# Attention's by-key stage in pairs of steps, in a one-core early-fusion transformer block

## The chip, the cores and the metric

The kernel runs on one core of one Trainium2 chip, as one launch. The metric is the device time in microseconds (us), as the median of several runs. TensorE is called PE below, VectorE DVE, ScalarE ACT, GpSimd POOL, SyncE SP; TensorE's weight loads have a row of their own, PEld.

## The reference

32 images and 32 texts go through an embedding and one transformer block of width 192. Cut to what matters:

```python
h = concat([conv_16x16(pixels) + pos, round_clip(table[x_txt]) / 1024], axis=1)   # 25 + 128 = 153 tokens
n = layernorm(h)
q, k, v = n @ Wq.T + bq, n @ Wk.T + bk, n @ Wv.T + bv                              # 12 heads of 16
scores = einsum('bhid,bhjd->bhij', q, k) / 4 + chebyshev_bias(alphas)
h = h + einsum('bhij,bhjd->bhid', softmax(scores), v)
n = layernorm(h)
h = h + expert(n, shared) + sum over the best 2 of 3 routed experts
# expert(x) = (silu(x @ gate) * (x @ up)) @ down, inner width 384
```

All inputs and the output are fp32. The kernel keeps that precision by splitting operands into high and low parts; queries and keys are stacks of bf16 parts.

## The kernel before, in words

The 32 batch rows are worked in 8 groups of 4 (NB = 4, so 4 x 153 = 612 tokens). Every engine's program is written out by hand, group after group, in `group(g)` of each engine's block; semaphores (`Count`) join them. There is no scheduler: the order in the file is the order on the engine.

A group goes through these stages on PE: scores by query (only for each query's maximum, `txt_by_query`, `img_by_query`); values; scores by key, probabilities and contexts (**the by-key stage**, the one that the change touches); gate and up projections of four experts (`gate_up`, 24 of them), between which PE turns the next group's tokens and projects its queries and keys. The down projections of group g - 1 (`down`, 20 units of three matmuls) are spread over group g's first stages.

The by-key stage has 12 steps s. Step s is batch row b = s // 3 and four heads (t = s % 3). A step has four blocks on PE:

- `txt_by_key` (line 1088): four bf16 matmuls, keys of 128 text tokens by 153 queries, 128 output columns of the array. The first three heads go to one PSUM bank, the fourth to the next; each has its semaphore (`s2_a` after the third). ACT turns the first three into probabilities with `exps_a` (line 532).
- `img_by_key` (line 1053): four bf16 matmuls of 32 output columns each, side by side in the array, for the image keys. They lie in the bank of the fourth text head, and ACT turns both with `exps_b` (line 538).
- `context_img` (line 1102): one fp32 matmul (two passes in the trace) of 128 columns. It starts the step's context in a bank of `PV_BANK` = [5, 2], taken in turn, so it waits until DVE has copied the context of step s - 2 out (`pv_copied`).
- `context_txt` (line 1109): four fp32 matmuls of 32 columns (eight passes), which add the text values. `pv_done` follows.

DVE empties each context bank with `copy_ctx` (lines 753 and 754). When a batch row's three contexts are there, PE turns them (`turn_ctx`, line 1119), DVE normalises them and adds them to the residual (`add_ctx`, lines 760 to 768), takes mean and variance (686, 691), POOL makes the inverse deviation (`inv_std`, 445 and 448), DVE normalises (`norm`, 699 and 701), PE turns the result (`turn_x2`, 1004 and 1005), ACT and DVE split it (`high_x` 495, `split_x` 709 and 710). These pieces, and others of the next group, are hung on steps by the table `among(s)`; `SLOT` = [1, 3, 5, 10] names the steps after whose text scores a unit of `down` (line 1176) is run, which DVE adds with `combine` (line 835).

PE runs one step behind itself: text scores of s, image context of s - 1, image scores of s, text context of s - 1; a piece that `among(s)` names comes one step later on PE. DVE, in step s: the unit of that step, the copy of step s - 1, the pieces of `among(s)`. So PE's image context in step s needs the copy that DVE makes in its own step s - 2. Two probability buffers (`prob`) take turns.

```python
        def among(s):
            return {0: [("quant", 1)], 1: [("quant", 2)], 2: [("stat", 0), ("stat", 1)], 3: [("stat", 2), ("stat", 3)],
                    4: [("ctx", 0)], 5: [("stat", 4)], 6: [("norm2", 0)] + [("mv", t) for t in range(T)],
                    7: [("x2", 0), ("ctx", 1)], 8: [("norm1", 0)],
                    9: [("norm2", 1), ("norm1", 1)], 10: [("ctx", 2)], 11: [("x2", 1)],
                    12: [("norm2", 2), ("unit", E * T - 2), ("unit", E * T - 1), ("ctx", 3)]}.get(s, [])
```

Of the kernel before, what the change touches and what calls it, by code (L numbers as in the profile page):

```python
# [13 lines left out]
P = 128  # L14
# [52 lines left out]
def build(nc, a):  # L67
    ctx = ExitStack()
    with ctx:
# [55 lines left out]
        prob = [flat[:, i * 5 * S:(i + 1) * 5 * S] for i in range(2)]  # L125
        CT0 = EC // 2 * TOK - NB * QUADS * P
        ctxt = flat[:, CT0:CT0 + NB * QUADS * P].rearrange("p (b t c) -> p b t c", b=NB, t=QUADS)
# [4 lines left out]
        sg = sb("sg", [P, 2, WIDEST])  # L132
        rt = sb("rt", [P, 8, T, 3])
# [78 lines left out]
        NORMED_EARLY = 2  # L212

# [277 lines left out]
        def _(act):  # L491
# [35 lines left out]
            def exps_a(g, s):  # L527

                s2_a.wait(act, g, s + 1)
                if s >= 2:  # L530
                    pv_done.wait(act, g, s - 1)
                nc.scalar.activation(prob[s % 2][:, 0:3 * S], ps[:, 3 * (s % 2), 0:3 * S], ACT.Exp, scale=0.25  # L532
                                     ).then_inc(exp_a.handle, 1)

            def exps_b(g, s):

                s2_b.wait(act, g, s + 1)
                nc.scalar.activation(prob[s % 2][:, 3 * S:5 * S], ps[:, 3 * (s % 2) + 1, 0:2 * S], ACT.Exp, scale=0.25  # L538
                                     ).then_inc(exp_b.handle, 1)
# [64 lines left out]
            def group(g, first=False, left=1):  # L604
# [13 lines left out]
                for s in range(NB * QUADS + 2):  # L618
                    if s < NB * QUADS:
                        exps_a(g, s)  # L620
                    for what, t in among(s - 1):
                        if what == "x2":
                            high_x(g, t, x2t_done, x2_high, x2t, x2_cols, X2_BANK[t])
                    if s < NB * QUADS:
                        exps_b(g, s)
# [31 lines left out]
        def _(dve):  # L657
# [92 lines left out]
            def copy_ctx(g, s):  # L750
                b, t, bank = s // QUADS, s % QUADS, PV_BANK[s % 2]
                pv_done.wait(dve, g, s + 1)
                v.tensor_copy(ctxt[:, b, t], ps[:, bank, 0:TXT])
                v.tensor_copy(ctxi[:, t, IMG * b:IMG * (b + 1)], ps[:, bank, TXT:S]).then_inc(pv_copied.handle, 1)  # L754
# [144 lines left out]
            def group(g, first=False, left=1):  # L899
# [76 lines left out]
        def _(pe):  # L976
# [119 lines left out]

            def context_img(g, s):
# [304 lines left out]
```

## Time and profile before

| | |
|---|---|
| median of 3 runs | 778.51 us (776.08, 778.51, 778.70) |
| profiled execution, its own time | 777.87 us |
| its span, first to last instruction | 776.1 us |
| mean granted TensorE clock | 0.99 |
| PE busy (matmuls) | 743.9 us, 96% |
| DVE / ACT / POOL busy | 494.6 / 314.2 / 129.6 us |
| one by-key stage, group 3 (331.63 to 351.66 us) | 20.03 us |

The profiled execution lies 1.8 us around its span and 0.6 us under the median. Times within the trace are from the span's start. A matmul's own time holds its way through the array, and matmuls overlap, so a block's cost on PE is read from one block's start to the next one's, not from its duration.

### The profile page before, as it was taken

The page shows a single profiled execution, that of the slowest core. Times are in us where ns is not written, and L with a number is a line of the kernel's source. Part 1 is how long each engine was busy: PE and PEld are TensorE (multiplying, and loading weights), DVE is VectorE, ACT ScalarE, POOL GpSimd, SP SyncE. Part 2 cuts the span into 40 slices and gives each one's busy share as a digit, 9 for nine tenths or more (in the row PEclk, how much of TensorE's full clock was granted, in tenths as well). Part 3 has the DMA queues.
Part 4 walks back from the last instruction along what each step waited for, and adds up shares of the span by engine and source line. Part 5 has one row for each costly group of instructions (what it writes and reads, how often), then busy time and mean ns, then how long its engine had stood idle before and what let it go on. Part 6 is the DMA issues. An engine that isn't in the chain of part 4 may idle for free.

```text
span 776.1 us, 17159 instructions
## 1 busy us (share of the span) xinstructions
PE 743.9 (96%) x6580; PEld 655.1 (84%) x6580; DVE 494.6 (64%) x1495; ACT 314.2 (40%) x720; POOL 129.6 (17%) x178
## 2 busy tenths in 40 slices
PE   3888999999999999999999999999999999999998
PEld 1765799879998899879998799878998699987987
DVE  6556854778376863879367773868547783748433
ACT  2416552264423563155522553145522644235320
POOL 2234120311121220310202110301203102101000
PEclk9998999999999999999999999999999999999999
DMA  7880032100500022000401004000221005000000
GB/s 232 213 272 8 2 90 64 30 22 5 153 16 15 26 64 90 23 8 26 127 27 29 25 22 134 22 9 26 89 65 26 23 5 153 1 5 27 1 1 24
DMA packets 37933, 42.68 MB, mean 55 GB/s; under 512 B 9288, under 2 KB 34968, under 8 KB 37662
## 3 DMA queue, kind: packets, MB, share of 16 engines
q1 hardware_dynamic: 35403, 37.46, 16.5%
q0 software_dynamic: 1536, 3.15, 1.4%
q10 hardware_dynamic: 912, 0.98, 0.6%
q8 instruction: 52, 0.85, 0.5%
q14 instruction: 30, 0.24, 0.1%
HBM read 13.25 MB, written 4.73 MB: 23 GB/s over the span
## 4 chain that ended last, share of the span: by engine, by line
PE 82%; DVE 9%; DMA 3%; issue 2%; ACT 1%; POOL 1%; ACTq 1%; SPq 0%; DVEq 0%; POOLq 0%
PE ps L987 42%; PE ps L1176 19%; PE ps L1088 3%; PE ps L1045 3%; PE ps L1102 3%; PE ps L1053 3%; PE ps L1109 2%; PE ps L1004 2%; PE ps L1119 1%; DVE stats L686 1%; DVE h L768 1%; DVE ctx_n L762 1%; DMA k_stack<-qk_parts 1%; PE ps L1005 1%; PE ps L1036 1%
## 5 line engine op out<-in xcount | busy, mean ns | idle before, releaser
L987 PE MATMUL ps<-x2t,w_hi 128*128 128x256 f32 (+3 forms) x1200 | 290.9, 309 | 0.0
L987 PE MATMUL ps<-x2t,w_lo 128*128 128x256 f32 (+3 forms) x800 | 232.1, 303 | 0.0
L987 PEld LDWEIGHTS ps<-x2t,w_hi 128*128 128x128 f32 (+1 forms) x1200 | 201.5, 184 | 4.3 <-issue 0.3
L1176 PE MATMUL ps<-w_down,hid 128*128 128x192 f32 (+1 forms) x960 | 183.5, 334 | 1.9 <-DVE h L830 1.9
L819 DVE TENSOR_TENSOR hid<-sg,ps 128x256 f32<-128x256 f32 (+1 forms) x192 | 90.9, 473 | 138.1 <-PE ps L987 116.7
L1176 PEld LDWEIGHTS ps<-w_down,hid 128*128 128x128 f32 (+1 forms) x960 | 154.0, 187 | 6.7 <-DVE h L830 2.2
L987 PEld LDWEIGHTS ps<-x2t,w_lo 128*128 128x128 f32 (+1 forms) x800 | 147.0, 184 | 2.4 <-issue 0.5
L563 ACT ACTIVATE sg<-ps 128x256 f32<-128x256 f32 (+1 forms) x192 | 81.5, 425 | 124.3 <-PE ps L987 121.8
L735 DVE TENSOR_REDUCE mx<-ps 128x4 f32<-128x612 f32 x96 | 73.6, 785 | 9.4 <-PE ps L1045 9.4
L835 DVE SCALAR_TENSOR_TENSOR h<-ps,rt,h 128x192 f32<-128x192 f32 (+1 forms) x120 | 49.9, 416 | 35.2 <-PE ps L1176 32.7
L532 ACT ACTIVATE hid<-ps 128x459 f32<-128x459 f32 x96 | 53.2, 554 | 31.6 <-PE ps L1088 22.3
L431 POOL DMA_INDIRECT tok<-in_table,token_ids x32 | 31.2, 975 | 187.6 <-issue 177.7
L538 ACT ACTIVATE hid<-ps 128x306 f32<-128x306 f32 x96 | 41.0, 427 | 43.6 <-PE ps L1053 40.4
L454 POOL TENSOR_TENSOR qk_parts<-qk_rest,qk_parts 128x306 bf16<-128x306 f32 x48 | 35.1, 755 | 103.2 <-ACT qk_parts L525 103.2
L445 POOL TENSOR_TENSOR var_eps<-mv,eps 128x1 f32<-128x1 f32 (+2 forms) x40 | 7.8, 196 | 252.4 <-DVE mv L691 252.4
L1102 PE MATMUL ps<-hid,v_img 128*128 128x153 f32 x192 | 46.4, 324 | 2.7 <-DVE ctxi L754 2.7
L1088 PE MATMUL ps<-q_stack,k_stack 128*128 128x153 bf16 x384 | 43.2, 236 | 3.8 <-DMA q_stack<-neg_max_scratch 3.8
L1088 PEld LDWEIGHTS ps<-q_stack,k_stack 128*128 128x128 bf16 x384 | 24.8, 99 | 25.0 <-issue 17.9
L1045 PE MATMUL ps<-k_stack,q_stack 126*128 126x153 bf16 x384 | 40.9, 233 | 3.6 <-DVE mx L735 2.8
L1109 PE MATMUL ps<-hid,v_txt 128*32 128x153 f32 x768 | 42.5, 297 | 0.0
L1045 PEld LDWEIGHTS ps<-k_stack,q_stack 126*128 126x128 bf16 x384 | 30.2, 99 | 11.1 <-DVE mx L735 5.3
L987 PE MATMUL ps<-x1t,w_hi 128*128 128x306 f32 x144 | 37.2, 323 | 1.2 <-DVE x1t L710 1.0
(125 smaller groups left out, 965.6 us busy)
## 6 DMA issues: line engine op xcount, KB each, us to landing
q_stack<-qk_parts SPq DMA_DIRECT2D x48, 160.0 KB, 3.0
k_stack<-qk_parts SPq DMA_DIRECT2D x45, 160.0 KB, 2.9
q_stack<-qk_parts SPq DMA_DIRECT2D x48, 80.0 KB, 2.3
hid<-in_w_split SPq DMA_DIRECT2D x8, 458.0 KB, 6.4
k_stack<-qk_parts SPq DMA_DIRECT2D x42, 80.0 KB, 2.1
out<-h SPq DMA_DIRECT2D x8, 384.0 KB
hid<-in_patches SPq DMA_DIRECT2D x4, 300.0 KB, 9.8
w_down<-in_w_down SPq DMA_DIRECT2D x1, 1152.0 KB, 8.4
```

The lines of the kernel that those rows point to most:

```text
L532: nc.scalar.activation(prob[s % 2][:, 0:3 * S], ps[:, 3 * (s % 2), 0:3 * S], ACT.Exp, scale=0.25).then_inc(exp_a.handle, 1)
L538: nc.scalar.activation(prob[s % 2][:, 3 * S:5 * S], ps[:, 3 * (s % 2) + 1, 0:2 * S], ACT.Exp, scale=0.25).then_inc(exp_b.handle, 1)
L563: nc.scalar.activation(sg[:, j % 2, 0:n], ps[:, GU_BANKS[j % 3][0], 0:n], ACT.Silu).then_inc(silu_done.handle, 1)
L735: v.tensor_reduce(mx[:, c:c + 4].rearrange("p (k h) -> p k h", k=2), ps[:, bank:bank + 2, 0:2 * S].rearrange("p k (h c) -> p k h c", h=2), ...
L819: v.tensor_tensor(hid[:, ec, SHARE[hf]], sg[:, j % 2, 0:n], ps[:, GU_BANKS[j % 3][1], 0:n], ALU.mult).then_inc(hid_done.handle, 1)
L835: v.scalar_tensor_tensor(h2[r, t], ps[r, bank, 0:D], rt[r, 7, t, e - 1:e], h2[r, t], ALU.mult, ALU.add).then_inc(comb_done.handle, 1)
L987: ins = mm(out, l, r, start=(i == 0), stop=(i == 4))
L1045: ins = mm(ps[:, bank + i // 2, S * (i % 2):S * (i % 2 + 1)], left[rows, 4 * t + i, c:c + TXT], right[rows, 4 * t + i, c:c + S], start=Tru ...
L1088: ins = mm(ps[:, bank + i // 3, at:at + S], k_stack[:, 4 * t + i, c:c + TXT], q_stack[:, 4 * t + i, c:c + S], start=True, stop=True)
L1102: mm(ps[:, PV_BANK[s % 2], 0:S], v_img[:, s // QUADS, s % QUADS], prob[s % 2][:, 4 * S:5 * S], start=True, stop=False)
L1109: ins = mm(ps[32 * i:32 * i + 32, PV_BANK[s % 2], 0:S], v_txt[:, b, 4 * t + i], prob[s % 2][:, S * i:S * (i + 1)], start=False, stop=True)
L1176: ins = mm(ps[0:n_tok(t), bank, 0:D], hid[:, CH * e + c, tok_cols(t)], w_down[:, CH * e + c], start=(c == 0), stop=(c == CH - 1))
```

## The change

The six pairs of steps become six passes q (a seventh drains). On PE pass q is: text scores of steps 2q and 2q + 1; the units of both steps; the pieces of `among(2q - 2)` and `among(2q - 1)`; image contexts of 2q - 2 and 2q - 1; image scores of 2q and 2q + 1; text contexts of 2q - 2 and 2q - 1. ACT takes both `exps_a`, the pieces, both `exps_b`. DVE takes the units of both steps, then the copies of steps 2q - 4 and 2q - 3, then the same pieces as PE. There are four probability buffers; the turned contexts of a batch row go to one of two buffers in place of one of four (one of the two lies in `sg`, the silu's output), so a copy into them waits for the row before last to be turned. The banks of the contexts, the matmuls, the copies and all other pieces are the same ones.

```diff
-        prob = [flat[:, i * 5 * S:(i + 1) * 5 * S] for i in range(2)]
+        prob = [flat[:, i * 5 * S:(i + 1) * 5 * S] for i in range(4)]
...
+        ctxt = [at[:, 0:QUADS * P].rearrange("p (t c) -> p t c", t=QUADS)
+                for at in (flat[:, 4 * 5 * S:], sg[:].rearrange("p i c -> p (i c)"))]
...
+        PAIRS = NB * QUADS // 2
...
-                if s >= 2:
-                    pv_done.wait(act, g, s - 1)
+                if s >= 4:
+                    pv_done.wait(act, g, s - 3)
...
-            def copy_ctx(g, s):
+            def copy_ctx(g, q):
+                for s in (2 * q, 2 * q + 1):
+                    b, t, bank = s // QUADS, s % QUADS, PV_BANK[s % 2]
+                    pv_done.wait(dve, g, s + 1)
+                    if t == 0 and b >= 2:
+                        ct_done.wait(dve, g, b - 1)
+                    v.tensor_copy(ctxt[b % 2][:, t], ps[:, bank, 0:TXT])
+                    v.tensor_copy(ctxi[:, t, IMG * b:IMG * (b + 1)], ps[:, bank, TXT:S]).then_inc(pv_copied.handle, 1)
...
-                for s in range(NB * QUADS + 1):
+                for q in range(PAIRS + 1):
                     if not first:
-                        for u in unit_after(s):
+                        for u in unit_after(2 * q) + unit_after(2 * q + 1):
                             combine(g - 1, u)
-                    if s:
-                        copy_ctx(g, s - 1)
-                    for what, i in among(s):
+                    if q >= 2:
+                        copy_ctx(g, q - 2)
+                    for what, i in among(2 * q - 2) + among(2 * q - 1):
                         event(what, i)
+                copy_ctx(g, PAIRS - 1)
+                for what, i in among(2 * PAIRS):
+                    event(what, i)
...
+                for q in range(PAIRS + 1):
+                    if q < PAIRS:
+                        for s in (2 * q, 2 * q + 1):
+                            txt_by_key(g, s)
+                    if not first:
+                        for u in unit_after(2 * q) + unit_after(2 * q + 1):
+                            if u >= E * T - 3:
+                                x2_split.wait(pe, g, 1)
+                            down(g - 1, u)
+                    for what, i in among(2 * q - 2) + among(2 * q - 1):
                         event(what, i)
+                    if q:
+                        if q == 1 and not first:
+                            comb_done.wait(pe, g - 1, FIRST + 3)
+                        context_img(g, 2 * q - 2)
+                        context_img(g, 2 * q - 1)
+                    if q < PAIRS:
+                        img_by_key(g, 2 * q)
+                        img_by_key(g, 2 * q + 1)
+                    if q:
+                        context_txt(g, 2 * q - 2)
+                        context_txt(g, 2 * q - 1)
```

Two places show how instructions moved. The first is PE from the turning of the first batch row's contexts (reads `hid`, three transposes) to the first turning of the second layernorm's result (reads `xn`). The kernel before (lines 1088, 1119, 1102, 1053, 1109, 1004):

```order
L1119 MATMUL ps<-ident,hid 128x128 [waits pv_copied]
L1119 MATMUL ps<-ident,hid 128x128 x2
L1102 MATMUL ps<-hid,v_img 128x153 [waits pv_copied,exp_b]
L1053 MATMUL ps<-q_stack,k_stack 32x153 x4
L1109 MATMUL ps<-hid,v_txt 32x153 [waits exp_a]
...
L1102 MATMUL ps<-hid,v_img 128x153 [waits pv_copied,exp_b]
...
L1102 MATMUL ps<-hid,v_img 128x153 [waits pv_copied,exp_b]
...
L1088 MATMUL ps<-q_stack,k_stack 128x153 [waits exp_b]
L1004 MATMUL ps<-ident,xn 128x128 [waits xn2_done,comb_done]
```

The changed kernel (the same pieces at lines 1099, 1135, 1117, 1064, 1125, 1015):

```order
L1135 MATMUL ps<-ident,hid 128x128 [waits pv_copied]
L1135 MATMUL ps<-ident,hid 128x128 x2
L1117 MATMUL ps<-hid,v_img 128x153 [waits pv_copied,exp_b] x2
L1064 MATMUL ps<-q_stack,k_stack 32x153 x8
L1125 MATMUL ps<-hid,v_txt 32x153 [waits exp_a]
L1125 MATMUL ps<-hid,v_txt 32x153 x3
L1125 MATMUL ps<-hid,v_txt 32x153 [waits exp_a]
L1125 MATMUL ps<-hid,v_txt 32x153 x3
...
L1099 MATMUL ps<-q_stack,k_stack 128x153 [waits exp_b]
L1015 MATMUL ps<-ident,xn 128x128 [waits xn2_done,comb_done]
```

Before, three steps' contexts lie between the two turnings; now two do, and two steps' text scores. The second place is DVE, from the unit of step 5 on: `combine` (835, now 843), the copies out of the context banks (753 and 754, now 761 and 762), the pieces. The kernel before:

```order
L691 BN_AGGR mv<-stats 128x2 [waits ln_stat2]
L835 SCALAR_TENSOR_TENSOR h<-ps,rt,h 128x192 [waits comb_done,down_done]
L753 COPY hid<-ps 128x128 [waits pv_done]
L754 COPY ctxi<-ps 128x25
L686 BN_STATS stats<-tok 128x6
L753 COPY hid<-ps 128x128 [waits pv_done]
L754 COPY ctxi<-ps 128x25
L699 TENSOR_SCALAR xn<-h,mv,rstd 128x192 [waits x2t_done,rstd_ready2]
```

The changed kernel, from the same `combine`, and then from the statistics of the first turned row on:

```order
L843 SCALAR_TENSOR_TENSOR h<-ps,rt,h 128x192 [waits comb_done,down_done]
L761 COPY hid<-ps 128x128 [waits pv_done]
L762 COPY ctxi<-ps 128x25
L761 COPY hid<-ps 128x128 [waits pv_done]
L762 COPY ctxi<-ps 128x25
...
L695 BN_AGGR mv<-stats 128x2 [waits ln_stat2]
L690 BN_STATS stats<-tok 128x6
L761 COPY sg<-ps 128x128 [waits pv_done]
L762 COPY ctxi<-ps 128x25
L761 COPY sg<-ps 128x128 [waits pv_done]
L762 COPY ctxi<-ps 128x25
L703 TENSOR_SCALAR xn<-h,mv,rstd 128x192 [waits x2t_done,rstd_ready2]
```

The copies behind the `combine` of step 5's unit were those of step 4 (its own image context two steps later waits for them); now they are those of steps 0 and 1, and the image contexts that wait for them stand on PE right behind that same unit.

## Rows read from the trace of the kernel before

**Rows 1.** The page: PE's busy time, and the chain that ended last, by engine.
```profile
PE 743.9 (96%) x6580; PEld 655.1 (84%) x6580; DVE 494.6 (64%) x1495; ACT 314.2 (40%) x720; POOL 129.6 (17%) x178
PE 82%; DVE 9%; DMA 3%; issue 2%; ACT 1%; POOL 1%; ACTq 1%; SPq 0%; DVEq 0%; POOLq 0%
```
**Rows 2.** Busy time by stretch (PE, PEld, DVE, ACT, POOL, clock): by-key stages of groups 3, 7.
```profile
331.60:351.70 20.10, 19.87 (x256) 14.07 (x253) 14.76 (x60) 12.57 (x29) 2.94 (x6) 1.00 0.06 17
...
689.30:709.70 20.40, 19.81 (x255) 14.04 (x253) 11.54 (x47) 12.54 (x27) 1.47 (x4) 1.00 0.05 18
```
**Rows 3.** Timeline of PE (start, length, engine, line): stage's ends and step 11.
```profile
331.63 0.43 PE L1088 MATMUL ps<-q_stack,k_stack 128*128 128x153 bf16 x4
...
349.06 0.44 PE L1088 MATMUL ps<-q_stack,k_stack 128*128 128x153 bf16 x4
349.34 0.49 PE L1119 MATMUL ps<-ident,hid 128*128 128x128 f32 x3
349.67 0.42 PE L1102 MATMUL ps<-hid,v_img 128*128 128x153 f32 x2
350.02 0.25 PE L1053 MATMUL ps<-q_stack,k_stack 128*32 128x153 bf16 x4
350.10 0.43 PE L1109 MATMUL ps<-hid,v_txt 128*32 128x153 f32 x8
350.46 0.33 PE L1004 MATMUL ps<-ident,xn 128*128 128x128 f32 x1
...
351.66 0.57 PE L1176 MATMUL ps<-w_down,hid 128*100 128x192 f32 x2
```
**Rows 4.** Timeline of PE: a down unit, then steps that wait, to the first x2.
```profile
335.84 1.18 PE L1176 MATMUL ps<-w_down,hid 128*128 128x192 f32 x6
336.86 0.42 PE L1102 MATMUL ps<-hid,v_img 128*128 128x153 f32 x2
...
340.19 0.49 PE L1119 MATMUL ps<-ident,hid 128*128 128x128 f32 x3
...
341.32 0.44 PE L1088 MATMUL ps<-q_stack,k_stack 128*128 128x153 bf16 x4
...
342.12 0.25 PE L1053 MATMUL ps<-q_stack,k_stack 128*32 128x153 bf16 x4
...
342.56 0.44 PE L1088 MATMUL ps<-q_stack,k_stack 128*128 128x153 bf16 x4
343.23 0.50 PE L1102 MATMUL ps<-hid,v_img 128*128 128x153 f32 x2 [0.23 <-DVE ctxi L754]
...
344.38 0.27 PE L1004 MATMUL ps<-ident,xn 128*128 128x128 f32 x1
```
**Rows 5.** Timeline of ACT: three of the by-key stage's exponentials.
```profile
332.48 0.42 ACT L538 ACTIVATE hid<-ps 128x306 f32<-128x306 f32 x1
332.78 0.56 ACT L532 ACTIVATE hid<-ps 128x459 f32<-128x459 f32 x1
...
342.42 0.43 ACT L538 ACTIVATE hid<-ps 128x306 f32<-128x306 f32 x1
```
**Rows 6.** Timeline of DVE: unit sums, copies, and the end of the first norm.
```profile
337.06 0.42 DVE L835 SCALAR_TENSOR_TENSOR h<-ps,rt,h 128x192 f32<-128x192 f32 x1 [0.44 <-PE ps L1176]
...
342.38 0.42 DVE L835 SCALAR_TENSOR_TENSOR h<-ps,rt,h 128x192 f32<-128x192 f32 x1
342.71 0.28 DVE L753 COPY hid<-ps 128x128 f32<-128x128 f32 x1
342.91 0.17 DVE L754 COPY ctxi<-ps 128x25 f32<-128x25 f32 x1
...
343.84 0.31 DVE L701 TENSOR_SCALAR xn<-h,mv,rstd 128x64 f32<-128x64 f32 x1
```
**Rows 7.** Busy time by stretch: the kernel's tail, around its one later clock fall.
```profile
752.00:754.00 2.00, 1.07 (x6) 1.08 (x7) 1.06 (x5) 0.00 (x0) 0.00 (x0) 1.00 0.00 0
754.20:757.50 3.30, 3.30 (x12) 3.13 (x11) 0.71 (x2) 0.00 (x0) 0.00 (x0) 0.50 0.00 0
```

More of the change, by code:

```diff
@@ L617, in group @@
                     act.wait_ge(img_stored, 32)
[L618 to L621, printed above, removed]
+                for q in range(PAIRS + 1):
+                    if q < PAIRS:
+                        exps_a(g, 2 * q)
+                        exps_a(g, 2 * q + 1)
+                    for what, t in among(2 * q - 2) + among(2 * q - 1):
                         if what == "x2":
                             high_x(g, t, x2t_done, x2_high, x2t, x2_cols, X2_BANK[t])
-                    if s < NB * QUADS:
-                        exps_b(g, s)
+                    if q < PAIRS:
+                        exps_b(g, 2 * q)
+                        exps_b(g, 2 * q + 1)
                 if left:
@@ L1095, in img_by_key, with context @@
                            ).then_inc(s2_b.handle, 1)
+            def context(s):
+                return PV_BANK[s % 2], slice(0, S)
             def context_img(g, s):
@@ L1101, in context_img @@
                     pv_copied.wait(pe, g, s - 1)
-                mm(ps[:, PV_BANK[s % 2], 0:S], v_img[:, s // QUADS, s % QUADS], prob[s % 2][:, 4 * S:5 * S],
+                bank, c = context(s)
+                mm(ps[:, bank, c], v_img[:, s // QUADS, s % QUADS], prob[s % 4][:, 4 * S:5 * S],
                    start=True, stop=False)
@@ L1106, in context_txt @@
                 b, t = s // QUADS, s % QUADS
+                bank, c = context(s)
                 exp_a.wait(pe, g, s + 1)
                 for i in range(4):
-                    ins = mm(ps[32 * i:32 * i + 32, PV_BANK[s % 2], 0:S], v_txt[:, b, 4 * t + i],
-                             prob[s % 2][:, S * i:S * (i + 1)], start=False, stop=True)
+                    ins = mm(ps[32 * i:32 * i + 32, bank, c], v_txt[:, b, 4 * t + i],
+                             prob[s % 4][:, S * i:S * (i + 1)], start=False, stop=True)
                 ins.then_inc(pv_done.handle, 1)
@@ L1258, in event @@
                             qk(g + 1, i)
[L1260 to L1277 removed]
+                for q in range(PAIRS + 1):
+                    if q < PAIRS:
+                        for s in (2 * q, 2 * q + 1):
[6 more added lines that the diff above has]
+                    for what, i in among(2 * q - 2) + among(2 * q - 1):
+                        event(what, i)
+                    if q:
[3 more added lines that the diff above has]
+                        context_img(g, 2 * q - 1)
+                    if q < PAIRS:
+                        img_by_key(g, 2 * q)
[3 more added lines that the diff above has]
+                        context_txt(g, 2 * q - 1)
+                for what, i in among(2 * PAIRS):
+                    event(what, i)
                 if first:
```

29 lines of the change are left out of this document (3 added, 26 removed).

## The prediction

> **What bounds the kernel now.** I read the page first, then the stage by stretches, then the timelines of PE, DVE and ACT through one by-key stage. The page has PE busy 96% of the span and 82% of the chain that ended last on PE [rows 1]: whatever PE saves or waits is the kernel's time, unless another engine ends later. By stretches the by-key stage has PE busy 19.87 of 20.10 us [rows 2], and that number misleads: a matmul's time holds its way through the array, so short waits don't show as idle. Starts of blocks show them. One stage of the six middle groups runs from 331.63 to 351.66, 20.03 us [rows 3].
>
> In a step that waits for nothing PE's blocks cost, start to start [rows 3]: text scores 0.28, image context 0.35, image scores 0.08, text context 0.36, together 1.07. Three fp32 transposes take 0.33, so 0.11 for 128 columns and 0.13 for 153; the image context's two passes are then 0.26 of its 0.35, and the text context's two rounds 0.26 of its 0.36. The other 0.09 and 0.10 are paid where PE goes from 128-column to 32-column matmuls and back. A unit of `down` costs 1.02 (335.84 to 336.86, [rows 4]). So the stage's own work is 12 x 1.07 + 4 x 1.02 + 13 transposes x 0.11 = 18.35, and 20.03 - 18.35 = 1.68 us is waiting: mostly for ACT's second exponential (step 341.32 to 342.56 takes 1.24, not 1.07), once for DVE's copies (342.56 to 343.23, [rows 4]).
>
> **The change part by part.**
>
> *Fewer changes of width.* Twelve steps change width twice; six passes do too. Six times 0.19 is saved: own work 18.35 - 1.16 = 17.19 us. By pass: pass 0 1.82 (two text scores 0.55, unit 1.02, change 0.10, two image scores 0.15); passes 1, 2, 5 2.95 each (0.55 + 1.02 + image contexts 0.61 + 0.15 + text contexts 0.62); pass 3 2.26 (transposes 0.33 for the unit); pass 4 2.48 (five transposes 0.55 for the unit); pass 6 1.78.
>
> *ACT.* Four exponentials take at most 2 x (0.56 + 0.43) = 1.98 us, less where they follow each other (332.48 to 332.78 is 0.30 for one of 0.42, [rows 5]); a pass of PE is 1.93 without any unit or transpose, so ACT is not the bound. One wait is left, in pass 1, which is short in front: image scores 0 start at 1.67, the exponential 0.30 later (342.12 to 342.42, [rows 4, 5]) and ends 0.43 after that, at 2.40; the fourth text matmul of step 2, which overwrites its bank, could have started at 2.02. With the next one's 0.03 and the signal 0.05: **0.45 us**. From pass 2 on the exponentials end before PE asks.
>
> *Copies behind a unit.* The image contexts of pass q need the copies of steps 2q - 4 and 2q - 3, which DVE now makes in its own pass q, behind that pass's unit sum; the unit's matmuls stand on PE just before these contexts. Before, one whole step and more lay between. The price: the sum starts 0.20 after PE has finished the unit (336.86 to 337.06, [rows 4, 6]), the copy 0.33 after that (342.38 to 342.71), it ends 0.37 later (343.08), and PE starts 0.15 after (343.23); weights that were not loaded ahead add 0.08 (0.50 against 0.42, [rows 4]). Together **1.1 us**, in passes 2 and 5; passes 0 and 1 have a unit but no copies, pass 3 has copies only, which end during its text scores. Behind the waiting contexts stand the next image scores, so ACT and the next pass wait too.
>
> *The first layernorm row.* The pieces `ctx 0` and `x2 0` were three steps apart on PE and are one pass apart now. Between them runs a chain through DVE, POOL and DVE: from the start of the transposes at 340.19 [rows 4] to the end of the norm at 344.15 [rows 6], 3.96 us, and 0.15 to PE, 4.1. Before, PE had 4.19 us of steps in between and did not wait (344.38). Now it has transposes 0.33, contexts and image scores 0.61 + 0.15 + 0.62, text scores 0.55: 2.26. The chain itself stays as long: DVE has one statistic and two copies inside it, which fit while POOL works. PE stands at `x2 0` for **1.8 us**. With it wait the turning of the second row, contexts 6 and 7 and image scores 8 and 9.
>
> *The end.* Pass 6 begins with turning the third row, which needs the copy of step 8: text context 8 ends 0.43 after its start, the copy takes 0.04 + 0.37 + 0.15, together 0.99, and PE is there 0.62 after that start: **0.4 us**. The last copies then come behind `ctx 2` and `x2 1` on DVE, some 3.5 us after that turning; PE has 1.78 us of the pass and two units of 1.0 first, 3.8: covered, with 0.3 to spare. If that cover is gone, gate and up start late by what is missing.
>
> *At nothing:* the copies' added wait for a turned row (turned a pass earlier), and the two more probability buffers (they let ACT run ahead; no instruction is added).
>
> Sum for a middle group: 17.19 + 0.45 + 1.1 + 1.8 + 1.1 + 0.4 = 22.04 against 20.03: **+2.0 us**. The last group's stage took 0.3 more before [rows 2] and its waits are the same latencies: +1.7. The first group has no units: the wait in pass 2 goes, that in pass 5 is then set by `ctx 1` on DVE; between nothing and +2 I take +1.2. Six middle groups: 12.0 + 1.7 + 1.2 = +15 us on the profiled execution's 777.9, which is 0.6 under the median of 778.5. I predict a median of **793.5 us**, 1.9% slower.
>
> A rule speaks to the copies: the Trainium skill, Perfetto Trace Analysis, Optimizing Tensor Performance (Matmuls), says that independent matmul groups should rotate through different PSUM banks, so that emptying one overlaps the next group's matmuls. Contexts of a pair fill both banks at once here; by the rule four banks would take the 2 x 1.1 us out and leave the middle group at -0.2. The wait for a copy at 343.23 [rows 4] agrees with it.
>
> **The rivals.**
>
> *Faster: the waits are covered.* If DVE's copies and the norm came in time, what is left is the widths (-1.16), the old waits (-1.68) and the new 0.45: -2.4 us a group, 8 x 2.4 = 19 less, 759 us. For it speaks that DVE is busy 14.8 of 20.1 us [rows 2], so it has room on average; it decides where the copy of step 2q - 4 lands within 0.55 us of the pass's start even with a unit. Against it stands DVE's program order, which puts the unit's sum in front, and the 3.96 us that were measured. 6%. The Trainium skill's TensorEngine Tiling (Array Packing), Key Properties, has the rule on this side: changing the tiling mode drains the engine; the 0.09 and 0.10 at each change of width agree, and by that rule alone the change is a gain.
>
> *The clock falls too.* PE's waits of 1.8 and 1.1 us stand close together in passes 4 and 5. In the kernel's tail PE was busy 1.07 of 2.00 us, and then the granted clock was 0.50, which is 1.2 GHz, from 754.20 to 757.50: 12 matmuls of a `down` unit in 3.30 us, 0.275 each against 0.17 at 1.00, so 1.3 us lost [rows 4, 7]. If that happens in four to eight stages, 5 to 10 us come on top: 799 to 804 us. For it: the wait is as long as the one in the tail. Against it: none of the shorter waits of these by-key stages did it, their clock is 1.00 [rows 2]. 25%.
>
> *No change: half of the waits are covered.* If the copies of passes 2 and 5 are there in time and only the norm's chain bites, the sum is 22.04 - 2.2 = 19.84, -0.2 a group, 777 us. It needs copies ahead of unit sums on DVE, and they are behind. 8%.
>
> **How the numbers follow.** The forecast's own spread is 787 to 799: the two unit waits and the norm wait may each be 0.3 off in eight groups, and the first group 1 either way. It has 57%, the clock 25%, no change 8%, faster 6%; 4% I can't name. The range 785 to 805 takes in the forecast and the clock and leaves out no change and faster. About 0.5% (4 us) can be told from no change here. Faster by more: 6%. Within: 8%. Slower: 86%.
>
> **What would show it.** In the changed profile's PE timeline: two text scores 0.55 apart from the next block, image contexts 0.61 and text contexts 0.62 for a pair (widths); idle before the image contexts of passes 2 and 5 put down to DVE's second copy (some 0.8 us shown, since 0.25 hides behind the last matmul); idle before the first `x2` transposes put down to DVE's norm (1.5 shown); hardly any idle for ACT. The stage should last 22 us. I am wrong if the contexts of pass 2 follow the unit at once, if `x2 0` follows the text scores at once, or if the stage is under 20 us. A clock row under 1.00 in middle stages would show the second rival.

## The result, and the profile after

The changed kernel took **796.12 us** (median; 795.55 to 796.57), the kernel before 777.74 us on the same chip (776.08 to 778.70): a ratio of 1.0241, with a 95% interval of 1.0222 to 1.0259. The profiled execution took 796.57 us, 18.7 more than that of before.

The page of the changed kernel, PE's busy time and the chain that ended last by engine, which answer to [rows 1]:

```profile
PE 733.8 (92%) x6580; PEld 660.3 (83%) x6580; DVE 496.8 (63%) x1495; ACT 305.1 (38%) x720; POOL 129.2 (16%) x178
...
PE 78%; DVE 12%; issue 4%; DMA 2%; POOL 1%; ACT 1%; SPq 0%; DVEq 0%; ACTq 0%; POOLq 0%
```

PE has as many matmuls as before and is busy 10 us less, yet the span is 18.6 us longer: PE stands. DVE's share of the chain went from 9 to 12%, and DVE has hardly more work than before (496.8 us busy against 494.6): it is waited for longer.

Busy time by stretch of the changed kernel (PE, PEld, DVE, ACT, POOL, clock), for the by-key stages of groups 3 and 7 as in [rows 2], and around the clock's fall in the tail as in [rows 7]:

```profile
338.50:360.90 22.40, 18.65 (x256) 14.55 (x253) 14.77 (x60) 11.81 (x29) 2.88 (x6) 1.00 0.07 23
706.10:728.30 22.20, 18.48 (x254) 14.50 (x252) 10.95 (x45) 11.72 (x27) 1.47 (x4) 1.00 0.06 20
769.50:772.20 2.70, 0.79 (x6) 0.60 (x5) 2.11 (x14) 0.00 (x0) 0.00 (x0) 1.00 0.00 0
772.20:775.60 3.40, 3.40 (x12) 3.34 (x12) 0.65 (x2) 0.00 (x0) 0.00 (x0) 0.50 0.00 0
```

In a stage of 22.3 us PE is now idle for 3.75 us that show, against 0.23 before; the granted clock is 1.00 in both stages, and over the whole stretch from 72.5 to 772.1 us, which holds the six middle stages and the last.

The timeline of PE through that stage (start, length, engine, line, tile, count; in brackets the idle time ahead and what ended it). L1099 are text scores, L1064 image scores, L1117 image contexts, L1125 text contexts, L1192 a unit of `down`, L1135 the turning of a context row, L1015 that of a layernorm row:

```profile
338.56 0.70 PE L1099 MATMUL ps<-q_stack,k_stack 128*128 128x153 bf16 x8
339.23 1.24 PE L1192 MATMUL ps<-w_down,hid 128*128 128x192 f32 x6
340.40 0.32 PE L1064 MATMUL ps<-q_stack,k_stack 128*32 128x153 bf16 x8
340.65 0.37 PE L1099 MATMUL ps<-q_stack,k_stack 128*128 128x153 bf16 x3
341.19 0.56 PE L1099 MATMUL ps<-q_stack,k_stack 128*128 128x153 bf16 x5 [0.16 <-ACT hid L540]
...
343.98 0.71 PE L1099 MATMUL ps<-q_stack,k_stack 128*128 128x153 bf16 x8
344.53 1.18 PE L1192 MATMUL ps<-w_down,hid 128*128 128x192 f32 x6
346.60 0.79 PE L1117 MATMUL ps<-hid,v_img 128*128 128x153 f32 x4 [0.89 <-DVE ctxi L762]
...
348.09 0.71 PE L1099 MATMUL ps<-q_stack,k_stack 128*128 128x153 bf16 x8
...
350.35 0.71 PE L1099 MATMUL ps<-q_stack,k_stack 128*128 128x153 bf16 x8
352.61 0.30 PE L1015 MATMUL ps<-ident,xn 128*128 128x128 f32 x1 [1.55 <-DVE xn L705]
...
354.56 0.71 PE L1099 MATMUL ps<-q_stack,k_stack 128*128 128x153 bf16 x8
...
357.18 0.79 PE L1117 MATMUL ps<-hid,v_img 128*128 128x153 f32 x4 [0.89 <-DVE ctxi L762]
...
358.04 0.69 PE L1125 MATMUL ps<-hid,v_txt 128*32 128x153 f32 x16
358.99 0.55 PE L1135 MATMUL ps<-ident,hid 128*128 128x128 f32 x3 [0.25 <-DVE ctxi L762]
...
360.87 0.90 PE L1192 MATMUL ps<-w_down,hid 128*100 128x192 f32 x4
...
370.55 0.33 PE L1015 MATMUL ps<-ident,xn 128*128 128x128 f32 x1 [0.28 <-DVE x1t L714]
```

The stage lasts from 338.56 to 360.87, 22.31 us, against 20.03 [rows 3]. Taken from the start of one pass's text scores to the next, and set beside the working of the prediction:

| pass | 0 | 1 | 2 | 3 | 4 | 5 | 6 | sum |
|---|---|---|---|---|---|---|---|---|
| forecast, own work and wait | 1.82 | 2.95 + 0.45 | 2.95 + 1.1 | 2.26 | 2.48 + 1.8 | 2.95 + 1.1 | 1.78 + 0.4 | 22.04 |
| measured | 2.09 | 3.33 | 4.11 | 2.26 | 4.21 | 4.10 | 2.21 | 22.31 |

(Pass 6 has no text scores. It is taken to begin 0.62 after the start of the last pair's text contexts at 358.04, so its wait is within its 2.21.)

Pass 0 needs one more row, of PE's weight loads: the unit at 339.23 waits for DVE, which adds the unit before it from 338.76 to 339.18.

```profile
339.23 0.95 PEld L1192 LDWEIGHTS ps<-w_down,hid 128*128 128x128 f32 x6 [0.17 <-DVE h L843]
```

The timeline of DVE in pass 2, and then in pass 4 (L843 adds a unit, L761 and L762 are the copies, L768 begins the context row, L690 is a statistic of the next group, L703 and L705 are the row's norm), answering to [rows 6]:

```profile
345.75 0.42 DVE L843 SCALAR_TENSOR_TENSOR h<-ps,rt,h 128x192 f32<-128x192 f32 x1 [1.47 <-PE ps L1192]
346.08 0.28 DVE L761 COPY hid<-ps 128x128 f32<-128x128 f32 x1
346.28 0.18 DVE L762 COPY ctxi<-ps 128x25 f32<-128x25 f32 x1
...
349.16 0.23 DVE L768 RECIPROCAL rsum<-ps 128x12 f32<-128x12 f32 x1 [0.52 <-PE ps L1135]
...
350.82 0.33 DVE L690 BATCH_NORM_STATS2 stats<-tok 128x6 f32<-128x192 f32 x1
351.06 0.27 DVE L761 COPY sg<-ps 128x128 f32<-128x128 f32 x1
...
351.54 0.17 DVE L762 COPY ctxi<-ps 128x25 f32<-128x25 f32 x1
351.86 0.38 DVE L703 TENSOR_SCALAR xn<-h,mv,rstd 128x192 f32<-128x192 f32 x1
352.15 0.31 DVE L705 TENSOR_SCALAR xn<-h,mv,rstd 128x64 f32<-128x64 f32 x1
```

At 345.75 DVE has just stood idle for 1.47 us, with contexts to copy that PE had finished in pass 1, and still adds the unit first, because its program has the unit ahead of the copies. ACT's exponentials (two of 459 columns in 1.00 us from 344.39) end before they are asked for, but for the one at 341.19, as read ahead from [rows 5].

### The profile page after: what moved, and what is told of

It is laid out like the page before. It is cut to its first block, busy times and chain, and to the rows that moved or that the text cites. A ratio compares the mean times of both kernels' runs of the same rounds, so it can differ in the third digit from the quotient of the medians.

```text
span 794.7 us, 17159 instructions
## 1 busy us (share of the span) xinstructions
PE 733.8 (92%) x6580; PEld 660.3 (83%) x6580; DVE 496.8 (63%) x1495; ACT 305.1 (38%) x720; POOL 129.2 (16%) x178
## 4 chain that ended last, share of the span: by engine, by line
PE 78%; DVE 12%; issue 4%; DMA 2%; POOL 1%; ACT 1%; SPq 0%; DVEq 0%; ACTq 0%; POOLq 0%
PE ps L998 39%; PE ps L1192 19%; PE ps L1056 3%; PE ps L1099 3%; PE ps L1117 3%; PE ps L1064 2%; PE ps L1125 2%; PE ps L1008 2%; PE ps L1015 2%; DVE stats L690 1%; PE ps L1135 1%; DVE h L776 1%; DVE ctx_n L770 1%; DVE xn L703 1%; DMA tok<-in_table,token_ids 1%
## 5 line engine op out<-in xcount | busy, mean ns | idle before, releaser
L1192 PE MATMUL ps<-w_down,hid 128*128 128x192 f32 (+1 forms) x960 | 183.8, 335 | 1.9 <-DVE h L838 1.9
L1192 PEld LDWEIGHTS ps<-w_down,hid 128*128 128x128 f32 (+1 forms) x960 | 154.1, 187 | 7.6 <-DVE h L838 2.2
L843 DVE SCALAR_TENSOR_TENSOR h<-ps,rt,h 128x192 f32<-128x192 f32 (+1 forms) x120 | 50.0, 416 | 62.0 <-PE ps L1192 59.9
L534 ACT ACTIVATE hid<-ps 128x459 f32<-128x459 f32 x96 | 48.2, 555 | 25.7 <-PE ps L1099 21.5
L540 ACT ACTIVATE hid<-ps 128x306 f32<-128x306 f32 x96 | 35.7, 425 | 55.4 <-PE ps L1064 55.4
L1117 PE MATMUL ps<-hid,v_img 128*128 128x153 f32 x192 | 35.1, 305 | 13.5 <-DVE ctxi L762 13.5
L1015 PE MATMUL ps<-ident,xn 128*128 128x128 f32 x80 | 24.5, 306 | 24.3 <-DVE xn L705 12.3
L1117 PEld LDWEIGHTS ps<-hid,v_img 128*128 128x128 f32 x192 | 28.2, 193 | 17.4 <-issue 17.4
L1099 PE MATMUL ps<-q_stack,k_stack 128*128 128x153 bf16 x384 | 37.0, 237 | 5.0 <-DMA q_stack<-neg_max_scratch 3.8
L1099 PEld LDWEIGHTS ps<-q_stack,k_stack 128*128 128x128 bf16 x384 | 26.4, 100 | 16.8 <-issue 12.2
```

What stands on the lines that cost most here:

```text
L534: nc.scalar.activation(prob[s % 4][:, 0:3 * S], ps[:, 3 * (s % 2), 0:3 * S], ACT.Exp, scale=0.25).then_inc(exp_a.handle, 1)
L540: nc.scalar.activation(prob[s % 4][:, 3 * S:5 * S], ps[:, 3 * (s % 2) + 1, 0:2 * S], ACT.Exp, scale=0.25).then_inc(exp_b.handle, 1)
L843: v.scalar_tensor_tensor(h2[r, t], ps[r, bank, 0:D], rt[r, 7, t, e - 1:e], h2[r, t], ALU.mult, ALU.add).then_inc(comb_done.handle, 1)
L1015: nc.tensor.transpose(ps[:, bank, 0:P], x[:, t, 0:P], ident[:])
L1099: ins = mm(ps[:, bank + i // 3, at:at + S], k_stack[:, 4 * t + i, c:c + TXT], q_stack[:, 4 * t + i, c:c + S], start=True, stop=True)
L1117: mm(ps[:, bank, c], v_img[:, s // QUADS, s % QUADS], prob[s % 4][:, 4 * S:5 * S], start=True, stop=False)
```

## The experiments

The theory at the outset: the widths are a gain, and the loss is two places in DVE's order (copies behind a unit's sum; the norm chain with too little PE work beside it). Each of the first three kernels undoes one place or both.

**Copies ahead of the sums.** In the changed kernel, DVE's own loop:

```diff
+                    if q >= 2:
+                        copy_ctx(g, q - 2)
                     if not first:
                         for u in unit_after(2 * q) + unit_after(2 * q + 1):
                             combine(g - 1, u)
-                    if q >= 2:
-                        copy_ctx(g, q - 2)
```

> The changed kernel with one edit: in each pass DVE makes the two copies ahead of the unit's sum, not behind it. My theory: PE's waits behind the down units of passes 2 and 5 (1.06 and 1.05 us in the changed kernel's stage of group 3) are made by that order. The wait in pass 2 should go, that in pass 5 should shrink to some 0.2, where the copies then follow the chain of the second turned row on DVE: -1.9 us in seven groups, about 783 us against 796. Rival (the banks themselves: two contexts fill both banks, so the next pair waits whatever DVE's order is): the waits stay, 794 to 797 us.

Measured: 781.46 us (780.77 to 781.71), ratio to the kernel before 1.0054 (1.0033 to 1.0076). As expected: 14.7 us come back with not one instruction added or removed, and with the same two PSUM banks. In its PE timeline the unit of pass 2 runs straight into the contexts:

```profile
338.36 1.18 PE L1192 MATMUL ps<-w_down,hid 128*128 128x192 f32 x6
339.38 0.68 PE L1117 MATMUL ps<-hid,v_img 128*128 128x153 f32 x4
...
345.41 0.30 PE L1015 MATMUL ps<-ident,xn 128*128 128x128 f32 x1 [1.55 <-DVE xn L705]
```

**The first layernorm row a pass later.** Its turning moves from pass 4 to pass 5, and the last placed unit from pass 5 to pass 3, so that it still comes ahead of the turning, with which it shares a PSUM bank:

```diff
-                    7: [("x2", 0), ("ctx", 1)], 8: [("norm1", 0)],
-                    9: [("norm2", 1), ("norm1", 1)], 10: [("ctx", 2)], 11: [("x2", 1)],
+                    7: [("ctx", 1)], 8: [("norm1", 0)],
+                    9: [("norm2", 1), ("norm1", 1), ("x2", 0)], 10: [("ctx", 2)], 11: [("x2", 1)],
...
-        SLOT = [1, 3, 5, 10]
+        SLOT = [1, 3, 5, 7]
```

> The changed kernel with the first x2 turning one pass later on PE, ACT and DVE (behind the norms of that pass), and the unit of step 10 moved to step 7 so that it still comes ahead of it in its bank. My theory: PE's wait at that turning (1.71 us in group 3) is the latency of the chain through DVE, POOL and DVE, about 4.1 us, against 2.26 us of PE work; a pass more gives PE about 4.5 us of work, so the wait goes in all eight groups: -13 us, 783 us. The unit waits stay, one of them now in pass 3. Rival (DVE is short of time and PE waits for its total work): the time only moves to the next wait for DVE, 793 us or more.

Measured: 795.61 us (791.90 to 796.28), 1.0221 (1.0187 to 1.0255). The theory's number missed by over 12 us and the rival's held: the wait of 1.55 us is gone from its place, and others grew. (The rival's reason, DVE's total work, is tried under "Earlier work for DVE".) The waits of PE for DVE in this kernel's stage:

```profile
346.99 0.79 PE L1117 MATMUL ps<-hid,v_img 128*128 128x153 f32 x4 [0.89 <-DVE ctxi L762]
351.01 0.55 PE L1135 MATMUL ps<-ident,hid 128*128 128x128 f32 x3 [0.80 <-DVE ctxi L762]
354.20 0.55 PE L1135 MATMUL ps<-ident,sg 128*128 128x128 f32 x3 [0.71 <-DVE ctxi L762]
357.32 0.79 PE L1117 MATMUL ps<-hid,v_img 128*128 128x153 f32 x4 [0.42 <-DVE ctxi L762]
359.69 0.55 PE L1135 MATMUL ps<-ident,hid 128*128 128x128 f32 x3 [0.81 <-DVE ctxi L762]
```

**Both.**

> Both edits in one kernel: copies ahead of the unit's sum, and the first x2 turning a pass later. If the two waits are separate, the savings add: a middle stage of about 18.5 us against 22.3 in the changed kernel and 20.0 in the kernel before, 764 to 770 us, faster than the kernel before by 1 to 2%. If DVE's work is the bound instead, or if the pairs save PE nothing, it ends at 778 us or above.

Measured: 779.71 us (779.11 to 780.23), 1.0033 (1.0020 to 1.0046), another miss, 10 us over its range. The stage is down to 20.44 us; three waits for copies are left (0.72, 0.42 and 0.82). By its DVE timeline DVE hardly pauses in the second half of that stage and stood idle for 5.1 us ahead of the five unit sums from the stage's start to pass 3 (0.56 + 0.87 + 1.87 + 0.89 + 0.92).

**Is it DVE's order by itself? The copies late in the kernel before.** Single steps, each copy made one step later:

```diff
-                    if s:
-                        copy_ctx(g, s - 1)
+                    if s >= 2:
+                        copy_ctx(g, s - 2)
+                    if s == NB * QUADS:
+                        copy_ctx(g, s - 1)
```

> The kernel before, in single steps, with one edit: DVE makes each copy one step later (the copy of step s - 2 in step s). PE's order is untouched and no pair exists. My theory: what costs is the lead that DVE's copies have over PE's image contexts, not the pairs; with one step less, contexts wait behind the chains of the turned rows (about 1.1, 2 and 1.3 us in a group, from the starts in the trace of the kernel before): +3 to +4.5 us a group, 800 to 815 us. Rival (the lead had slack, the pairs themselves cost): 776 to 781 us.

Measured: 819.46 us (818.01 to 820.72), 1.0547 (1.0523 to 1.0572): the theory's direction, and more than its range. PE waits 1.47, 1.99 and 1.12 us ahead of image contexts in one stage, each time for a copy. And behind the 1.99 us the granted clock (the sixth figure after the stretch's length) falls, here in group 3 and likewise in the other five middle stages:

```profile
364.40:367.50 3.10, 3.10 (x20) 2.79 (x21) 1.02 (x5) 0.60 (x2) 0.00 (x0) 0.50 0.00 0
```

The step with a unit that begins at 364.17 takes 3.71 us there, to 367.88, where 1.07 + 1.02 = 2.09 is its price at 1.00 [rows 3, 4]. Six times the 1.62 us lost is some 10 of this kernel's 42 us, and without them it would lie, by this estimate, at about 810 us, within the range. So the waits of late copies cost some 32 us without any pair, against the change's 18; the rest is the clock, which the theory had left out.

**Earlier work for DVE.** To the kernel with both edits: the next group's quantization, statistics, means and first two norms move into the half of the stage in which DVE was idle (and POOL makes that group's inverse deviations first):

```diff
-            return {0: [("quant", 1)], 1: [("quant", 2)], 2: [("stat", 0), ("stat", 1)], 3: [("stat", 2), ("stat", 3)],
-                    4: [("ctx", 0)], 5: [("stat", 4)], 6: [("norm2", 0)] + [("mv", t) for t in range(T)],
+            return {-2: [("quant", 1)], -1: [("quant", 2)], 0: [("stat", t) for t in range(T)], 2: [("mv", t) for t in range(T)],
+                    4: [("ctx", 0)], 6: [("norm2", 0)],
...
+                    if q == 3:
+                        event("norm1", 0)
+                        event("norm1", 1)
```

> Both earlier edits together (copies ahead of combines, the first layernorm row of a group one pass later), and the next group's quantization, statistics, means and norms spread over passes 0 to 3, where DVE was seen idle for some 5 us of each middle group. Theory (behind the change's latency chain the bound is DVE's serial work in the second half of a stage): the PE waits of 0.72, 0.42 and 0.82 us that stood for DVE's copies shrink by most of their sum, about 1.2 us in each middle group, so about 770 to 772 us, some 0.8% under the kernel before. Rival (those waits come from something else than how much DVE has ahead of the copies): it stays at about 779 us.

Measured: 777.81 us (775.66 to 779.36), 1.0004 (0.9991 to 1.0017): 2 us where 8 to 10 were expected. The waits are 0.69, 0.34 and 0.53, so the amount of DVE's work in that half was not the main thing that set them. The same on the kernel with the copies ahead alone:

> Copies ahead of combines and the next group's DVE work spread over passes 0 to 3, but the first layernorm row of a group where the change has it. Theory (the turn from the first context to its layernorm row is a chain of latencies, which a freer DVE does not shorten): the wait of about 1.6 to 1.7 us ahead of that row stays, only the later ones (0.35 and 0.27 us) shrink: 776 to 780 us. Rival (that wait too is DVE's load): it shrinks with it and the time falls to about 770 us or below.

Measured: 791.42 us (790.95 to 793.84), 1.0189 (1.0169 to 1.0209), outside both theories: 10 us slower than without that work moved. Two causes show. The early norms stand on DVE ahead of the first context row and wait 0.87 us for POOL, so the chain to the layernorm row ends later and PE stands 2.48 us instead of 1.55. And then, in five of the six middle stages, the granted clock falls; busy time by stretch, first behind a wait of 2.60 us in the one middle stage where it does not fall, then ahead of and behind the 2.48 us of group 3:

```profile
167.60:170.00 2.40, 2.40 (x41) 1.98 (x42) 1.49 (x5) 1.22 (x4) 0.00 (x0) 1.00 0.02 7
...
348.00:350.50 2.50, 0.07 (x2) 0.00 (x0) 1.83 (x9) 0.78 (x2) 0.76 (x2) 1.00 0.00 0
...
351.20:352.20 1.00, 1.00 (x6) 0.88 (x4) 0.74 (x3) 0.19 (x1) 0.00 (x0) 0.50 0.00 0
```

From the turning of the context row at 350.80 to the next unit at 354.62 are 3.82 us, where the changed kernel takes 2.26 (352.85 to 355.11): 1.56 us lost to the clock in that stage.

**What stands ahead of a copy.** Back to the kernel with both edits and the early work (777.8 us). There a pass's copies stand behind the statistics of a context row, and the means behind a unit's sum. Now a row's statistics come behind the next copies, the first row's norm goes between the second row's pieces, and its split ahead of the second row's norm. In DVE's loop (`among` and `add_ctx` change too):

```diff
                     if q >= 2:
                         copy_ctx(g, q - 2)
+                    if q == 2:
+                        for t in range(T):
+                            event("mv", t)
...
+                    if q == 4:
+                        moments(g, 0)
+                    if q == 5:
+                        moments(g, 1)
```

> The kernel with both edits and the next group's work spread, which ran at 777.8 us and whose PE still waits 0.69, 0.34 and 0.53 us in a middle group for copies that stand on DVE behind the work on a context row. Here only DVE's order is changed further: the copies of a pass come between the sum of a row and its statistics, and the next group's means come ahead of the combine. Theory (what costs is which work stands ahead of a copy on DVE, not how much DVE has to do): the 0.69 shrinks to some 0.1, the others to some 0.3 and 0.4, so about 0.7 us a middle group, 5 to 6 us: 771 to 774 us. Rival (DVE has no room left in this stretch, or the wait is the way from PE to DVE and back): 776 us or more.

Measured: 775.64 us (772.61 to 776.80), 0.9982 (0.9968 to 0.9995). The waits of 0.69 and 0.34 are gone, as the theory said, and one of 1.19 took their place, ahead of the turning of the third row: on DVE the second row's norm, which waits 0.38 us for POOL, and the first row's split now stood ahead of the copies of pass 6. The total missed by 2 us for that. With these two behind the copies, and PE's two turnings moved to match:

```diff
                         img_by_key(g, 2 * q + 1)
+                    if q == 5:
+                        turn_x2(g, 0, first, left)
...
-                    9: [("x2", 0), ("norm2", 1)], 10: [("ctx", 2)], 11: [("x2", 1)],
-                    12: [("norm2", 2), ("unit", E * T - 2), ("unit", E * T - 1), ("ctx", 3)]}.get(s, [])
+                    10: [("x2_dve", 0), ("norm2", 1), ("ctx", 2)],
+                    12: [("x2", 1), ("norm2", 2), ("unit", E * T - 2), ("unit", E * T - 1), ("ctx", 3)]}.get(s, [])
```

> The same order of the copies on DVE, and on PE the turning of the first layernorm row behind the last image scores and of the second behind the last text contexts, with the copies of pass 5 ahead of that row's norm. Theory (order on DVE): the waits of 0.69, 0.34 and 0.53 us shrink to 0.1 to 0.3 each, about 1.0 us a middle group, 769 to 772 us, unless the later second row delays the gate matmuls by what was won. Rival (no room on DVE): 776 us or more.

Measured: 773.79 us (772.71 to 777.73), 0.9966 (0.9949 to 0.9983), 2 us over the range. Its stage is 18.76 us, 1.27 shorter than before the change; 0.9 us went at the start of the gate phase, where PE waited 0.60 for a split on DVE behind two of the next group's norms. So these moved too:

```diff
-            return {0: [("x2", 2), ("norm1", 2)], 1: [("ctx", 4), ("norm1", 3)], 2: [("x1", 0), ("norm1", 4)],
+            return {0: [("x2", 2)], 1: [("ctx", 4)], 2: [("x1", 0), ("norm1", 4)],
...
-        NORMED_EARLY = 2
+        NORMED_EARLY = 4
```

> The kernel with the copies between and the second layernorm row later, which ran at 773.8 us. Its by-key stage is 1.27 us shorter than that of the kernel before, but 0.9 us of that are lost at the start of its gate phase, where PE waits 0.60 us for a split that stands on DVE behind the next group's third and fourth norm. Here these two norms run in pass 3, where DVE was idle for 0.64 us. Theory (same DVE work, another order): most of the 0.9 us goes, 0.5 to 0.8 us a middle group, 768 to 771 us, 0.7 to 1.1% under the kernel before. Rival (the gate phase's start is short of time on DVE in any order, or the norms delay the first context row as much): 773 us or more.

Measured: **767.40 us** (765.02 to 769.41), 0.9873 (0.9846 to 0.9900), a little under the range and 1.3% faster than the kernel before. Its page has DVE at 493.8 us of work, as before, and PE busy 96% of a span of 763.2 us. The profiled execution, 765.02 us, is the shortest of its six. PE's wait of 1.92 us in the tail was not followed by a clock fall in it, and from that wait to the end it took 21.5 us against 23.1 in the profiled execution of before. These 1.7 us of the 12.8 between the two lie in the tail, and no run shows that the order causes them. DVE at the place that mattered, and the one wait of PE for DVE that its stage still shows (L765 and L766 are the copies, L707 the norms, L851 the unit's sum, L694 a row's statistics):

```profile
336.60 1.24 DVE L707 TENSOR_SCALAR xn<-tok,mv,rstd 128x192 f32<-128x192 f32 x4
337.90 0.42 DVE L851 SCALAR_TENSOR_TENSOR h<-ps,rt,h 128x192 f32<-128x192 f32 x1
...
338.88 0.36 DVE L780 TENSOR_TENSOR h<-ctx_n,h 128x192 f32<-128x192 f32 x1
339.29 0.29 DVE L765 COPY sg<-ps 128x128 f32<-128x128 f32 x1
...
339.88 0.35 DVE L694 BATCH_NORM_STATS2 stats<-h 128x6 f32<-128x192 f32 x1
```

```profile
344.58 0.55 PE L1155 MATMUL ps<-ident,hid 128*128 128x128 f32 x3 [0.24 <-DVE ctxi L766]
```

(The only other wait shown is the 0.16 of pass 1 for ACT.) The four norms fill a gap in which DVE would have waited for the unit, and the copies come straight behind the addition of the row to the residual (L780), with its statistics after them.

**Single steps with the same care.** Is the gain that of the pairs, or of DVE's order? The kernel before, with copies ahead of sums, statistics behind the next copy, and the early work:

```diff
+            return {0: [("quant", 1), ("quant", 2)], 1: [("stat", 0), ("stat", 1)], 2: [("stat", 2), ("stat", 3), ("stat", 4)],
+                    3: [("mv", t) for t in range(T)],
+                    4: [("norm1", 0), ("norm1", 1), ("ctx", 0)], 5: [("moments", 0)], 6: [("norm2", 0)],
+                    7: [("x2", 0), ("ctx", 1)], 8: [("moments", 1)],
...
```

> The control for the fastest version (pairs, with DVE's order changed; 767.4 us): the kernel before, with single steps, and DVE's order changed in the same way (copies ahead of combines, a row's statistics behind the next copy, the next group's quantization, statistics and means in steps 0 to 3 and two of its norms in step 4). Theory (the gain of 1.3% comes from the pairs, whose savings are the changes of width and the waits for ACT's second exponential, both of which single steps keep): only the wait for DVE's copies in front of the first layernorm row can go, at most 0.2 to 0.4 us of a middle group, 774 to 778 us. Rival (the gain is that of DVE's order, and the pairs add nothing): 766 to 770 us.

Measured: 781.13 us (780.65 to 782.73), 1.0047 (1.0033 to 1.0061). Far from the rival's 766 to 770, but not what the theory gave either. The chain from the first context row's turning to its norm became 0.8 us longer (343.44 to 348.21, 4.77 us against 3.96 [rows 4, 6]), and PE waits 0.87 us at its end. Two things on DVE lengthen it: the two early norms stand ahead of the row and wait 1.18 us for POOL, so the row begins 0.46 later, and a copy and a unit's sum now stand between the row's addition and its statistics, which come 0.50 later. So this order brings single steps nothing, but the control carries a wait for POOL that the fastest version does not have. That no other order could bring single steps to 767 us is not shown: their stage without any wait would be 18.35 us by the prediction's working, under the 18.76 of the fastest version.

**The widths by themselves.** In the kernel with the copies ahead (781.46 us), each step's two contexts stay together, which adds two changes of width to a pass:

```diff
                         context_img(g, 2 * q - 2)
-                        context_img(g, 2 * q - 1)
...
                         context_txt(g, 2 * q - 2)
+                        context_img(g, 2 * q - 1)
                         context_txt(g, 2 * q - 1)
```

> The kernel with copies ahead of combines, with the image contexts and the text contexts of a pair of steps written one step after the other instead of both image contexts and then both text contexts: two more changes between narrow and wide matmuls in a pass, and no other work. Theory (a change of width costs about 0.095 us): 0.19 us a pass, with the pass ahead of the first layernorm row hiding its own, so 0.8 to 1.1 us a middle group and 6 to 9 us over the kernel with copies ahead of combines (781.5): 787 to 791 us. Rival (width changes are free, and what the pairs save per step has another source): 780 to 783 us.

Measured: 787.98 us (786.52 to 790.15), 1.0130 (1.0107 to 1.0153): within the range, for a price that was not the one expected. The timeline of its pass 3:

```profile
345.06 0.71 PE L1099 MATMUL ps<-q_stack,k_stack 128*128 128x153 bf16 x8
345.60 0.49 PE L1135 MATMUL ps<-ident,hid 128*128 128x128 f32 x3
345.93 0.43 PE L1117 MATMUL ps<-hid,v_img 128*128 128x153 f32 x2
346.29 0.32 PE L1064 MATMUL ps<-q_stack,k_stack 128*32 128x153 bf16 x8
346.43 0.44 PE L1125 MATMUL ps<-hid,v_txt 128*32 128x153 f32 x8
346.80 0.53 PE L1117 MATMUL ps<-hid,v_img 128*128 128x153 f32 x2
347.25 0.47 PE L1125 MATMUL ps<-hid,v_txt 128*32 128x153 f32 x8
347.65 0.71 PE L1099 MATMUL ps<-q_stack,k_stack 128*128 128x153 bf16 x8
```

The pass takes 2.59 us against 2.26 in the changed kernel: 0.33 for two changes, not 0.19. (Pass 2 takes 3.28 us against 2.94 in the kernel with the copies ahead, 0.34 more.) Part of it is hidden again, since the waits for the layernorm row and after it shrink (1.55 to 1.22 us for the first), so that a middle group grew by some 0.9 us.

## Why it came out so, point by point

- **Fewer changes of width: right.** Pass 3, which waits for nothing, took 2.26 us, the forecast to the hundredth; two single steps with that turning are 2 x 1.07 + 0.33 = 2.47 [rows 3]. The changed kernel has this gain once for each pair of steps. The Trainium skill, TensorEngine Tiling (Array Packing), Key Properties, has it that a change of tiling mode drains the engine; the trace agrees as far as that each added change has a price, 0.33 us for two.
- **ACT: right.** One wait, in pass 1: 3.33 us less 2.95 is 0.38, forecast 0.45.
- **Copies behind a unit: right.** 1.16 and 1.15 us in passes 2 and 5, forecast 1.1 each. With the same two PSUM banks, the copies ahead of the sum took the wait of pass 2 out, and all but some 0.3 of that of pass 5. By the rule quoted from the Trainium skill, Perfetto Trace Analysis, Optimizing Tensor Performance (Matmuls), more banks would take them out; no run here shows that.
- **The first layernorm row: right in place and size,** 1.73 us against 1.8.
- **The end: the wait right, the cover wrong.** 0.43 us in pass 6, forecast 0.4. But the last copies were put down as covered "with 0.3 to spare", and DVE does hand its lateness on: PE waits at 370.55 for the split of the next group's first token row, and the stretch from the first gate matmul to the last matmul of the next group's values grew from 63.94 to 64.16 us. A missed 0.2 us a group.
- **Pass 0: mis-sized,** 2.09 us for 1.82. Two terms were left out of its sum. The unit waits until DVE has added the unit before it, so it starts 0.67 after the text scores and not 0.55. And the pass has two changes of width, not one: behind its image scores PE goes back to 128 columns at once, so they take 0.25 (0.15 + 0.10). The working of the kernel before leaves out the two changes of step 0 in the same way; with all counted it is thirteen pairs of changes before against seven, so a saving of six stands.
- **The sum.** A middle stage grew by 2.28 us (forecast 2.0), a middle group by 2.5 with the gate phase; six of them 15.2 us (forecast 12.0). The last stage grew by 1.9 (1.7), the first group by 0.6 (1.2): the first group's estimate, set at the middle of a wide bound, was the farthest off in proportion; in microseconds most of the miss is pass 0 and the gate phase, six times 0.27 + 0.2. The remaining 0.9 us of the profiled 18.7 lie ahead of the first by-key stage, which began at 66.27 us; over the executions of other versions here it began between 63.94 and 66.46, so the change need not be their cause.
- **The rivals.** The clock rival did not come about: 1.00 from 72.5 to 772.1 us. It can come about, as two other kernels showed behind waits of 1.99 and 2.48 us, and it cost 1.62 and 1.56 us a stage there, against the 1.3 of [rows 7]. The faster rival, "the waits are covered", describes what the reordered version does. Its stage is 18.76 us against that rival's 17.64 (17.19 + 0.45), and it ended at 767.4 us, not 759: pass 0 is longer as above, pass 5, where the turning now stands between two narrow blocks, takes some 2.45 us for 0.55 + 0.61 + 0.15 + 0.22 + 0.62 = 2.15, and pass 6, with the wait for the copies, 2.27 for 1.78.

What the experiments added is the cause behind the two waits. It was argued as two prices. The copies ahead of the sums removed the first one. The kernels with the later layernorm row and with both edits showed that taking the second away passes it to the next block that needs DVE, as long as the rest of DVE's order stays. Moving work to idle time on DVE gained 2 us; an order that takes statistics, splits and norms that wait from ahead of the copies, with PE's two turnings and two more norms moved to match, gained 10 more.

## What to carry to other kernels

When steps are merged on one engine, a handshake with another engine can end up with less work beside it, as both waits did here: re-order the other engine's queue in the same edit, and judge the merge only then (here 796 us and 767 us for the same pairs). In a queue that runs in order ask of each entry what stands ahead of it and what that waits for, since the busy share (DVE's 63%) does not tell; and when a removed wait turns up elsewhere, follow the engine that ends it, not the place where it shows.

## What was not expected of the hardware

- The clock fell inside by-key stages. PE stood idle 1.19 and 1.55 us in such stages with the clock at 1.00 on both sides. Behind 2.48 us it was granted 0.50, 1.2 of 2.4 GHz, from 351.20 to 354.20 in the kernel with early work and the first layernorm row in place, and behind 1.99 us from 364.40 to 367.50 in single steps with late copies, as in the tail of the changed kernel from 772.20 to 775.60 behind 1.92 us. The length of the wait does not decide it alone: 2.60 us in the second group of the first of these kernels, and 1.92 us in the tail of the fastest version, were followed by 1.00. What does decide it these runs do not show.
- Two more changes of width cost 0.33 us, where the steps of the kernel before gave 0.09 and 0.10 each [rows 3]. The second image context stands there behind fp32 matmuls of 32 columns and takes 0.45 us to the next block; the first stands behind the turning's fp32 matmuls of 128 columns and takes 0.36. Whether the change of width or the loading of fp32 weights makes that difference was not told apart.
